# Eight residual reads of a pair of output tiles, spread one by one between eight weight pieces

**Profile.** How to read it: one execution, slowest core, us unless ns; L and a number is a source line. 1 busy time by engine, 2 the same in 40 slices (tenths; PEclk the granted TensorE clock), 3 DMA queues, 4 the chain that set the end, 5 groups by cost and what they waited for, 6 DMA issues and landing times.

```text
span 1515.2 us, 29189 instructions; the slowest of 8 cores (1508.5 to 1515.2 us)
## 1 busy us (share of the span) xinstructions
PE 1469.8 (97%) x8702; PEld 739.7 (49%) x8702; DVE 954.3 (63%) x1781; ACT 768.2 (51%) x1230; POOL 155.0 (10%) x350
## 2 busy tenths in 40 slices
PE   7899999999999999999999999999999999999997
PEld 5555544456666664444444444444444444444443
DVE  6855447556656643565767667676766778555666
ACT  4744336656666672325555455545555553444443
POOL 0000003124343341000000000000000000000000
PEclk9999999999999999999999999999999999999999
DMA  9961042002122124543666555565665585898876
GB/s 208 238 166 56 1 76 51 15 16 43 30 44 43 30 63 120 200 176 126 186 183 188 168 167 167 177 172 182 179 181 167 167 204 157 224 227 238 241 214 167
DMA packets 95878, 214.19 MB, mean 141 GB/s; under 512 B 41968, under 2 KB 41968, under 8 KB 91120
## 3 DMA queue, kind: packets, MB, share of 16 engines
q1 hardware_dynamic: 87728, 173.79, 39.7%
q0 software_dynamic: 8000, 38.54, 11.7%
HBM read 218.30 MB, written 16.78 MB: 155 GB/s over the span
## 4 chain that ended last, share of the span: by engine, by line
PE 82%; DVE 6%; DMA 6%; issue 3%; ACT 2%; SPq 1%; DVEq 0%; POOL 0%; ACTq 0%; POOLq 0%
PE ps_m__60 L1536 4%; PE ps_m__59 L1536 4%; PE ps_m__56 L1536 4%; PE ps_m__57 L1536 4%; PE ps_m__58 L1536 4%; PE ps_m__61 L1536 4%; PE ps_m__55 L1536 4%; PE ps_m__62 L1536 4%; PE ps_cx__42 L829 3%; PE ps_f__46 L741 3%; PE ps_cq__31 L598 2%; PE ps_m__59 L1624 2%; PE ps_m__57 L1624 2%; PE ps_m__60 L1624 2%; DMA wq<-w_uq_no 2%
## 5 line engine op out<-in xcount | busy, mean ns | idle before, releaser
L517 POOL TENSOR_TENSOR p<-p,mask__2 128x64 bf16<-128x64 bf16 (+1 forms) x256 | 95.5, 377 | 151.6 <-ACT p L1314 148.2
L1977 ACT ACTIVATE gate<-c,sgate_c__8 128x512 bf16<-128x512 f32 x88 | 63.3, 719 | 87.7 <-DVE c L1808 59.7
L1685 DVE TENSOR_TENSOR wc<-b,wc 128x1024 bf16<-128x1024 bf16 x132 | 90.6, 686 | 10.3 <-ACT b L1915 7.6
L1441 POOL DMA_DIRECT2D y<-t x28 | 15.1, 540 | 778.9 <-DVE t L1740 760.0
L1915 ACT ACTIVATE wc<-stg 128x1024 bf16<-128x1024 int32 x88 | 92.1, 1046 | 0.0
L1915 ACT ACTIVATE b<-stg 128x1024 bf16<-128x1024 int32 x88 | 91.9, 1045 | 0.0
L829 PE MATMUL ps_cx__42<-v,p 128*128 128x129 bf16 x832 | 87.8, 220 | 0.6 <-POOL p L517 0.3
L1953 ACT ACTIVATE dw<-dstg 128x512 bf16<-128x512 int32 (+1 forms) x90 | 59.0, 664 | 49.4 <-DMA dstg<-wd 20.2
L1953 ACT ACTIVATE db<-dstg 128x512 bf16<-128x512 int32 (+1 forms) x70 | 46.6, 666 | 72.4 <-DMA dstg<-wd 44.3
L1702 DVE TENSOR_TENSOR dw<-db,dw 128x512 bf16<-128x512 bf16 (+1 forms) x102 | 45.7, 448 | 56.2 <-ACT db L1953 46.4
L829 PEld LDWEIGHTS ps_cx__42<-v,p 128*128 128x128 bf16 x832 | 61.1, 97 | 38.1 <-issue 9.6
(11 more groups left out here) (509 smaller groups left out, 3136.2 us busy)
## 6 DMA issues: line engine op xcount, KB each, us to landing
stg<-wg SPq DMA_DIRECT2D x88, 512.0 KB, 6.6
stg<-wu SPq DMA_DIRECT2D x88, 512.0 KB, 6.9
dstg<-wd SPq DMA_DIRECT2D x96, 256.0 KB, 4.5
dstg<-wd SPq DMA_DIRECT2D x64, 320.0 KB, 5.7
x<-x_oth SPq DMA_DIRECT2D x8, 1024.0 KB, 10.9
x<-x_own SPq DMA_DIRECT2D x8, 1024.0 KB, 15.3
wo_sb<-w_o POOLq DMA_DIRECT2D x16, 512.0 KB, 5.3
x1t<-x_own SPq DMA_DIRECT2D x8, 1024.0 KB, 6.1
```

The costliest lines, as they stand in the source:

```text
L517: e.tensor_tensor(m.p[:, i % PRING, z0:a0 + 64], m.p[:, i % PRING, z0:a0 + 64], m.mask[:, 64 + z0 - a0:128], ALU.mult).then_inc(*pool.up(" ...
L1685: v.tensor_tensor(slot(m, i, r)[:, :], x[:, :], y[:, :], op).then_inc(*dve.up("mix", i, r))
L1977: a.activation(m.gate[:, b, ta * 512:(ta + 1) * 512], c[:, :], AF.Silu, scale=m.sgate_c[:, i + b:i + b + 1]).then_inc(*act.up("silu", i, w ...
```

**Starting point.**

| what | value |
|---|---|
| time, median of 3 runs | 1520.98 us (1519.71 to 1521.04) |
| profiled execution | 1517.21 us |
| its span, slowest core (core 1) | 1515.2 us |
| spans of the 8 cores | 1508.5 to 1515.2 us |
| TensorE busy | 1469.8 us (97%) |
| VectorE / ScalarE busy | 954.3 / 768.2 us |
| TensorE busy in 1307 to 1342 us | 35.00 us |
| TensorE busy in 1447 to 1482 us | 34.02 us |
| TensorE busy in 1482 to 1515.2 us | 24.37 us |
| granted clock in 1272 to 1482 us | 1.00 |
| weight pieces of 256 / 320 KB, issue to landing, median | 4.5 / 5.7 us |
| residual read of 128 KB (x1r), issue to landing, median | 5.8 us |
| SyncE's queue waits at L1407 for the previous pair | 36.2 us, 7 times |

**Task.**

```python
x = x + attention(layernorm(x), ...)
h = layernorm(x)
gate = silu(h @ ((wq_gate - 128) * s_gate[:, None]).T)
up = h @ ((wq_up - 128) * s_up[:, None]).T
x = x + (gate * up) @ ((wq_down - 128) * s_down[:, None]).T
```

**Modification.** The reads get an index q. The eight reads of pair p are queued one by one, each behind one of eight weight pieces, from piece 20p+16 to piece 20p+23; the last four of the last pair follow its last piece. The wait for the previous pair's c11 stands ahead of read (0, 0), now behind piece 20p+16, and the wait for c22 ahead of read (1, 0), behind piece 20p+20. What is read, and the waits of the weight pieces, stay the same.

```diff
-    def residual(p, a):
-        if p == 0:
-            e.wait_ge(*s.pe.at("m", NM - 1, M7))
-            e.wait_ge(*s.dve.at("mix", NM - 1, M7))
-            e.wait_ge(*s.x1_out[0].at(6))
-            e.wait_ge(*s.x1_out[1].at(7))
-        else:
-            e.wait_ge(*s.dve.at("y", p - 1, "c11" if a == 0 else "c22"))
+    def residual(p, a, q):
+        if q == 0:
+            if p == 0:
+                e.wait_ge(*s.pe.at("m", NM - 1, M7))
+                e.wait_ge(*s.dve.at("mix", NM - 1, M7))
+                e.wait_ge(*s.x1_out[0].at(6))
+                e.wait_ge(*s.x1_out[1].at(7))
+            else:
+                e.wait_ge(*s.dve.at("y", p - 1, "c11" if a == 0 else "c22"))
         src = d.x1_scr[a * 512:(a + 1) * 512, :].rearrange("(b t) f -> t b f", t=32)
-        for q in range(4):
-            f0 = 512 * q + 64 * p
-            e.dma_start(out=m.x1r[a][32 * q:32 * q + 32, :, :],
-                        in_=src[:, :, f0:f0 + 64]).then_inc(*s.x1_in[a][q].dma(p))
+        f0 = 512 * q + 64 * p
+        e.dma_start(out=m.x1r[a][32 * q:32 * q + 32, :, :],
+                    in_=src[:, :, f0:f0 + 64]).then_inc(*s.x1_in[a][q].dma(p))
...
     for j in range(4 * ND):
-        if j % (4 * NG) == 4 * NG - 1:
-            residual(j // (4 * NG), 0)
         down_weights(j)
-        if j % (4 * NG) == 4 * NG - 1:
-            residual(j // (4 * NG), 1)
+        k = j - (4 * NG - 4)
+        if k >= 0 and k % (4 * NG) < 8:
+            residual(k // (4 * NG), k % (4 * NG) // 4, k % 4)
+    for q in range(4):
+        residual(NP - 1, 1, q)
```

**After the run.** The kernel now needs 1.1% more time.

The changed kernel takes 1536.28 us (median; 1534.99 to 1539.15) beside 1520.46 us for the kernel before on the same chip: a ratio of 1.0107, 95% interval 1.0092 to 1.0122, so about 16 us slower. All ratios here compare undisturbed runs, and times of the experiments are given as the range of those.

A forecast was written before the change was run, and what follows sets the result against it. TensorE was taken to bound the stretch, busy 34 to 35 us of each 35 us pair. About 1.8 us gained in six pairs, 0.7 lost in the last: -1.1 us, giving 1519.9 us, range 1516.5 to 1524.5.

The forecast's parts named there:

- The step that failed: Middle pair: piece 20 queued at about T+4 instead of T+6.8, cast about 2 us earlier, freeing the eviction queued behind it.
- The 2.6 us of which 1.8 were to be gained: TensorE's waits for VectorE's evictions over all pairs, 2.6 us; about 1.8 us estimated gained in six pairs.
- That piece 17 would arrive in time in a middle pair: Middle pair: piece 17 queued at T+0.7, lands in 5.2 us, ready at T+7.1, wanted at T+9.5: no stall.
- The last pair: Last pair: piece 17 ready 1.3 us late, partly won back because piece 19 keeps its time; +0.7 us at the end.
- The other side: Pieces 17, 18 land in about 9 us; middle pairs stall too, 12 us, 1533 us; slower by over 0.2%: 0.22.

The follow-up runs named there:

- two bursts: The kernel before with its two bursts of four reads moved from around piece 19 to around piece 17: 1538.3 to 1542.8 us, ratio 1.0157.

**Why the prediction was wrong.**

It forecast 1519.9 us, practically no change; the kernel took 1536.28 us beside 1520.46, 1.07% slower.

**The main cause** is the place of the wait for the previous pair's output tile c11 (its moment is T). It moved from ahead of weight piece 19 to ahead of piece 17 of each pair, so that two more pieces, 640 KB, are queued only after T. With that wait alone added to the old kernel, the reads left in place, the time ratio was 1.0104, the whole of the loss. With the reads spread as in the change but begun two pieces later, the ratio was 0.9970. Spreading the reads is therefore not what costs; it gains 0.3% at the old place, and at the early place it is better than two bursts (1.0107 against 1.0157).

**The step that failed** was that queueing piece 20 sooner would cast it about 2 us sooner and free the evictions behind it, so that the middle pairs could only gain. Piece 20 was queued at T+4.3 us in a middle pair, as forecast (T+4), but cast at T+13.5 us, as late as before; over eight cores and five pairs the median moved by 0.3 us only, from T+12.5 to T+12.2. The prediction priced only piece 17's landing (5.2 us) and took 2 us off for piece 20; it put no price on what now has to pass ahead of pieces 20 to 23. From T to the cast of piece 23 the DMA engines were 0.98 busy in that pair (0.92 before). In these 19.4 us the queue's seven pieces and seven reads came in, 1984 + 896 = 2880 KB; the old kernel brought five pieces and eight reads, 1344 + 1024 = 2368 KB, in 16.0 us. That is 148 KB per us in both of these pairs. With more to move, piece 23 comes 3.4 us later in these two pairs, and 2.7 us later by the medians (17.7 and 15.0). Cutting the reads' bytes to a sixteenth, with the changed order and waits kept, brought piece 23 to T+14.7 us and the ratio to 0.9977: the backlog's volume is what the early wait turns into time.

**The 2.6 us of which 1.8 were to be gained** became 13.6 us. Those were TensorE's waits for VectorE to empty two accumulator banks. VectorE blends pieces 21 to 23 in between these evictions, so later pieces delay them, and TensorE waited up to 3.4 us in one pair. These waits add up to the loss. Five pairs (from T in pair 2 to T in pair 7) took 187.8 us on the slowest core instead of 170.8 (34.2 us a pair, where the prediction spoke of 35), and 176.8 on core 1. Five pairs have 770 matmuls of 0.216 us, 166.3 us in all. On core 1 TensorE's waits add 9.8 us to that, which leaves less than 1 us; on the slowest core they add 13.3 us, and the remaining 8 us fit matmuls at the lower clock (mean granted clock 0.95 over the five pairs, 1.00 on core 1). Without the waits the pace is TensorE's own: the kernel that spreads the reads but begins them two pieces later needed 33.2 to 33.3 us in four of its five pairs. That kernel also shows that the hoped-for gain was there to be had, with the wait left at its old place.

**That piece 17 would arrive in time in a middle pair** was right: forecast ready at T+7.1 us, it was cast at T+6.3 (5.5 us after queueing) and blended at T+7.5 to 8.0, and its product, wanted at T+9.5, did not wait. Watching only this first piece hid the later ones.

**The last pair** had the right mechanism and a term too small. Piece 17 was to be 1.3 us late; its product waited 1.62 us. But the cost at the end was put at 0.7 us. From T to the end the changed kernel needed 27.5 us and the old one 25.7 (medians of eight cores; 26.5 to 29.1 and 24.7 to 27.3), so about 1.8 us. One part of it on core 7 is the clock: after the wait, five matmuls took 2.29 us instead of 1.24.

**The other side**, named as the strongest objection with 1533 us, was pieces landing slowly behind the shared DMA engines. Side and root were right. The path was not: it put the stall on pieces 17 and 18 (about 9 us to land), but piece 17 was cast 5.5 us after its queueing, while piece 20 took 9.2 us, and the delay comes to TensorE through the evictions. That 1533 is near 1536.28 us is therefore luck in part. The kernel before already showed the signs: its DMA engines were 0.92 busy after T, and the volume behind T was to grow from 2368 to 2880 KB.

**Clock.** Core 7 suffers most. Its granted clock fell to 0.81 in 1341 to 1350 us, right after TensorE's wait of 3.4 us, and to 0.69 in 1488 to 1494 us, a stretch in which TensorE was busy for only 3.88 of 6 us; the levels are 1.2 and 2.4 GHz. Its mean was 0.988 against 0.994 on core 5, which ended 11.8 us earlier (1525.3 us). As an estimate, about 0.006 x 1537 = 9 us of that gap is the lower clock. The rest is about the difference in TensorE's waits in the down projection, 17.0 us on core 7 and 14.3 us on core 5.

That a wait in a queue stops the pieces behind it, though they need nothing from it, is seen in the kernel with one wait added: pieces 17 and 18 left only at T, and the ratio was 1.0104. The Trainium skill, page "DMA: Bandwidth & Descriptors", section "Anatomy of one DMA — SWDGE (gpsimd) path", notes that the DMA engines do not wait on semaphores; the issuing sequencer does, before it dispatches. The trace of this SyncE queue agrees.

**What to carry to other kernels.**

A wait in an in-order DMA queue delays everything queued behind it: moving one small read with its wait forward moves all transfers behind it, so count the bytes from the wait to the last piece that something waits for, and see in the old trace how busy the DMA engines are there; the landing time of one piece does not tell. Bytes over the old trace's rate is a rough estimate only: it fits the changed kernel (148 KB per us in both), but for the wait added alone it gives 3008 / 148 = 20.3 us, and piece 23 was cast at 17.2. Here spreading the small reads among the large pieces gained 0.3%, but only with the wait left behind the pieces that do not depend on it. If the late pieces are worked on by the engine that also empties the accumulators, a delay can reach TensorE as a wait for a bank, as it did here (13.6 us), before any factor is missing.

**What the runs showed of the hardware that was not expected.**

Small reads use up far more of the DMA engines than their bytes tell. The residual reads move 256 bytes at a time (64 floats). In 212 us the kernel with the reads spread but begun two pieces later used 0.90 of the DMA engines at 231 GB/s, and the changed kernel with its reads cut to a sixteenth 0.72 at 205 GB/s. The difference, 0.18 of the engines for 26 GB/s, is 144 GB/s at full use; the rest runs at 205 / 0.72 = 285 GB/s. A byte of the small reads thus costs about twice that of the rest. This is an estimate from two kernels and two cores; taken core by core, the same sum gives 1.4 to 3.1 times, with a median of 2.4.

The Trainium skill, page "DMA: Bandwidth & Descriptors", section "Why small descriptors are slow (HBM only)", counts 256/32 + 3 = 11 cycles for a 256-byte descriptor, so 11 instead of 8, an estimate of about 1.4 times from that page; the same page, section "Specifications", asks for 512 B or more for the full rate. The direction agrees with this case, and the rows here put the cost at 1.4 times or more.
